# The high part of a LayerNorm's transposed rows is made by ScalarE from PSUM, half by half, instead of by a VectorE cast

**Trace summary.** One profiled execution on the slowest core, in us unless ns is written; L12 is line 12 of the kernel. 1 busy time (PEld: TensorE's weight loads), 2 busy tenths in 40 slices (PEclk: granted clock), 3 DMA queues, 4 the chain that ended last, 5 costly groups with the idle time before them and its releaser, 6 DMA issues.

```text
span 227.2 us, 5526 instructions; the slowest of 8 cores (224.2 to 227.2 us)
## 1 busy us (share of the span) xinstructions
PE 211.4 (93%) x1410; PEld 188.7 (83%) x1410; DVE 170.8 (75%) x381; ACT 143.7 (63%) x302; POOL 144.3 (64%) x222
## 2 busy tenths in 40 slices
PE   6399997899789999999999899999999999999795
PEld 5299885698778999999998588998888999978595
DVE  2155666999999969688946978999999978795522
ACT  4347646568658667686846457588778765764261
POOL 1027759987968968656970994368998866083500
PEclk9859889999999999999999999999999999999999
DMA  4983998365473442437110047826632122000000
GB/s 97 303 261 117 241 197 314 127 199 216 123 251 114 144 162 97 170 113 229 50 50 0 0 136 202 259 81 155 155 131 95 15 82 87 10 0 0 3 0 23
DMA packets 9245, 28.44 MB, mean 125 GB/s; under 512 B 1152, under 2 KB 1920, under 8 KB 9216
## 3 DMA queue, kind: packets, MB, share of 16 engines
q1 hardware_dynamic: 9216, 28.10, 40.2%
HBM read 27.96 MB, written 0.13 MB: 124 GB/s over the span
## 4 chain that ended last, share of the span: by engine, by line
PE 78%; DVE 9%; issue 5%; DMA 3%; ACT 2%; SPq 1%; POOL 0%; DVEq 0%; ACTq 0%; POOLq 0%
PE cmix_ps L1020 18%; PE scores_ps L888 17%; PE g_ps L888 8%; PE x_ps L1031 7%; PE pT_ps L993 7%; PE q_bank L888 6%; PE pT_ps L888 4%; PE cmix_ps L888 4%; DMA raw_vo<-weights 3%; PE pT_ps L1001 1%; PE q_bank L914 1%; PE pT_ps L1193 1%; PE x_ps L888 1%; DVE cT_raw L685 1%; PE g_ps L1091 1%
## 5 line engine op out<-in xcount | busy, mean ns | idle before, releaser
L330 POOL TENSOR_TENSOR w_kq_parts<-raw_kq,w_kq_parts 128x256 fp32r<-128x256 f32 x72 | 51.1, 741 | 28.9 <-ACT w_kq_parts L437 28.9
L330 POOL TENSOR_TENSOR w_vo_parts<-raw_vo,w_vo_parts 128x256 fp32r<-128x256 f32 x72 | 54.1, 782 | 16.4 <-ACT w_vo_parts L437 16.4
L1020 PE MATMUL cmix_ps<-probsT,c_parts 128*128 128x256 f32 x384 | 49.8, 284 | 0.1
L1020 PEld LDWEIGHTS cmix_ps<-probsT,c_parts 128*128 128x128 f32 x384 | 47.5, 191 | 0.4 <-issue 0.3
L465 ACT ACTIVATE cT_raw<-scores_ps,softmax_stats 128x512 f32<-128x512 f32 x33 | 22.7, 689 | 10.9 <-DVE softmax_stats L672 9.9
L480 ACT ACTIVATE probsT<-pT_ps 128x512 fp32r<-128x512 f32 (+1 forms) x34 | 18.5, 585 | 12.2 <-PE pT_ps L993 12.0
L663 DVE TENSOR_REDUCE softmax_stats<-scores_ps 128x1 f32<-128x512 f32 x33 | 22.4, 680 | 1.7 <-PE scores_ps L888 1.5
L437 ACT ACTIVATE w_kq_parts<-raw_kq 128x1024 fp32r<-128x1024 f32 x18 | 19.1, 1063 | 4.8 <-DMA raw_kq<-weights 3.8
L694 DVE TENSOR_TENSOR probsT<-pT_ps,probsT 128x512 fp32r<-128x512 f32 (+1 forms) x34 | 21.3, 665 | 1.0 <-ACT probsT L480 0.2
L993 PE MATMUL pT_ps<-ident,cT_raw 128*128 128x128 f32 x132 | 19.4, 276 | 2.2 <-DVE cT_raw L685 0.9
L888 PE MATMUL scores_ps<-kS,qS 128*128 128x512 f32 x66 | 18.8, 405 | 1.3 <-ACT qS L446 1.3
(11 more groups left out here) (131 smaller groups left out, 423.7 us busy)
## 6 DMA issues: line engine op xcount, KB each, us to landing
raw_vo<-weights SPq DMA_DIRECT2D x19, 512.0 KB, 3.9
raw_kq<-weights SPq DMA_DIRECT2D x18, 512.0 KB, 5.5
pair_rows_sb<-pair_rows SPq DMA_DIRECT2D x16, 384.0 KB, 4.9
raw_kq<-weights SPq DMA_DIRECT2D x2, 256.0 KB, 4.5
cT_raw<-cT SPq DMA_DIRECT2D x1, 512.0 KB, 9.2
c_raw<-c_rows SPq DMA_DIRECT2D x1, 512.0 KB, 7.8
stage_bias<-stage_bias_rows SPq DMA_DIRECT2D x3, 128.0 KB, 5.4
xT_raw<-xT SPq DMA_DIRECT2D x1, 128.0 KB, 2.3
```

The source lines that it names most:

```text
L330: ins = nc.gpsimd.tensor_tensor(wS[half][:, s, LO, at], raw[half][:, n % RAW_SLOTS, at], wS[half][:, s, HI, at].bitcast(F32), ALU.subtract)
L1020: ins = nc.tensor.matmul(cmix_ps[:, j], cS[:, s, c, j * P:(j + 1) * P], probsT[:, part, c], start=(c == 0 and (part, s) == (HI, LO)), stop ...
```

**Timings so far.**

- time, median of 3 runs: 228.51 us (227.43 to 231.21)
- the profiled execution's own time: 228.71 us
- span of the slowest core in it (core 7): 227.2 us
- spans of the 8 cores: 224.2 to 227.2 us
- TensorE matmul busy: 211.4 us, 93%
- VectorE busy: 170.8 us, 75%
- GpSimd busy: 144.3 us, 64%
- ScalarE busy: 143.7 us, 63%

**Reference program.**

```python
def _L1_xattn_ref(x, xf_1, xf_2, ...):          # xf_1 = xf_2 = ctx_2048, fp32, 16 heads of 128
    h = _layer_norm(x, ln1_scale, ln1_offset)
    x = x + _cross_attention(h, xf_1, wq1, ...)
    h = _layer_norm(x, ln2_scale, ln2_offset)
    x = x + _cross_attention(h, xf_2, wq2, ...)
    h = _layer_norm(x, ln_mlp_scale, ln_mlp_offset)
    return x + gelu(h @ w_fc1 + b_fc1) @ w_fc2 + b_fc2

x = _L0_xattn_ref(x, ctx_2048, ...)             # x + alpha * attention(x, ctx) @ w_o, one head
x = _L1_xattn_ref(x, ctx_2048, ctx_2048, ...)
```

**Modification.** ScalarE makes the high part of each half straight from PSUM, by an Identity activation with the offset as bias and the scale as factor. VectorE makes the full value of the other half meanwhile (second half first), and the two swap; the halves now lie in two PSUM banks. The cast is gone. The low part waits for both. After the power operation GpSimd waits until VectorE has normalized the rows. In ScalarE's queue the new step stands, at the first LayerNorm, between the key copies 4 and 5 of layer 0; at the second ahead of key copy 7 of layer 1; at the third behind the Gelu's warm-up.

```diff
-        lnT_ps = x_ps[:, 0]
+        lnT_ps = (x_ps[:, 0, 0], pT_ps[:, 0, 0])
...
             def ln_rstd(k):
                 pool.wait_ge(var_ready, k + 1)
                 nc.gpsimd.tensor_tensor(rstd[:], var[:], minus_half[:], ALU.pow).then_inc(rstd_ready, 1)
+                pool.wait_ge(xn_ready, k + 1)
...
+            def normalized_hi(k):
+                act.wait_ge(lnT_done, k + 1)
+                for c in range(DC):
+                    if c:
+                        act.wait_ge(h_full_ready, 2 * k + 1)
+                    nc.scalar.activation(hT[:, HI, c], lnT_ps[c], ACT.Identity, bias=ln_vec(k, 1, c), scale=ln_vec(k, 0, c)).then_inc(h_hi, 1)
...
             split_hi(5, 0)
             keys_hi(0, 4)
+            normalized_hi(0)
             keys_hi(0, 5)
             split_hi(1, 1)
...
                 if l + 1 < LAYERS:
                     for k in range(5, 2 * KEY_PAIRS[l + 1] - 4):
+                        if k == 2 * KEY_PAIRS[l + 1] - 5:
+                            normalized_hi(l + 1)
                         keys_hi(l + 1, k)
                 else:
                     nc.scalar.activation(warm[:], ones[:, 0:1], ACT.Gelu)
+                    normalized_hi(LAYERS)
...
                 dve.wait_ge(lnT_done, k + 1)
-                for c in range(DC):
-                    ins = nc.vector.tensor_scalar(h_full[:, c], lnT_ps[:, c], ln_vec(k, 0, c), ln_vec(k, 1, c), ALU.mult, ALU.add)
-                link(ins)
-                nc.vector.tensor_copy(hT[:, HI], h_full).then_inc(h_hi, 1)
-                dve.wait_ge(h_hi, k + 1)
+                for c in (1, 0):
+                    if c == 0:
+                        dve.wait_ge(h_hi, 2 * k + 1)
+                    nc.vector.tensor_scalar(h_full[:, c], lnT_ps[c], ln_vec(k, 0, c), ln_vec(k, 1, c), ALU.mult, ALU.add).then_inc(h_full_ready, 1)
+                dve.wait_ge(h_full_ready, 2 * k + 2)
+                dve.wait_ge(h_hi, 2 * k + 2)
                 nc.vector.tensor_tensor(hT[:, LO], h_full, hT[:, HI].bitcast(F32), ALU.subtract).then_inc(h_lo, 1)
...
-                    pe.wait_ge(h_hi, l + 1)
+                    pe.wait_ge(h_hi, 2 * l + 2)
...
-                    ins = nc.tensor.transpose(lnT_ps[:, c], xn[:, c * P:(c + 1) * P], ident[:])
+                    ins = nc.tensor.transpose(lnT_ps[c], xn[:, c * P:(c + 1) * P], ident[:])
...
             for half in range(2):
                 pe.wait_ge(w_lo[half], DOWN_BLOCK)
-            pe.wait_ge(h_hi, LAYERS + 1)
+            pe.wait_ge(h_hi, 2 * LAYERS + 2)
```

More of the change, by code:

```diff
@@ L212, in build_program @@
                              "t_lo", "c_lo", "first_term_ready", "mix_ready", "x_lo", "x_added", "stage_bias_used"))
-        warm_ready, var_ready, xn_ready, h_hi, h_lo, gelu_lo, result_ready = (
-            sem(s) for s in ("warm_ready", "var_ready", "xn_ready", "h_hi", "h_lo", "gelu_lo", "result_ready"))
+        warm_ready, var_ready, xn_ready, h_hi, h_full_ready, h_lo, gelu_lo, result_ready = (
+            sem(s) for s in ("warm_ready", "var_ready", "xn_ready", "h_hi", "h_full_ready", "h_lo", "gelu_lo", "result_ready"))
         q_done, qT_done, vo_done, cvo_done, g_done, k_done, s_done, t_done, bc_done, c_done, x_done, o_done, lnT_done, up_done, down_done = (
```

**After the run.** Change in run time: +3.8%.

The changed kernel takes 237.73 us (236.82 to 247.72, 4 runs) against 228.27 us of the kernel before (4 runs): the ratio is 1.038, with a 95% interval of 1.032 to 1.044. It is 3.8% slower, where 229.9 us with a range up to 231.8 was forecast. Ratios are taken from executions in which no die was disturbed, so that they can differ slightly from the quotient of the medians, and for the change without GpSimd's wait, where four of eight executions had a disturbed die, single values are given instead of an interval.

The account below looks back on a forecast made before the run. TensorE (93% busy) was taken to bound the kernel; the three LayerNorms' 1.9 - 0.7 + 0.4 = +1.6 us on the profiled core, about +1.4 overall on 228.5, gave 229.9 us, range 227.8 to 231.8.

Parts of the forecast that it names:

- That TensorE bounds the kernel: Whole kernel: TensorE is 93% busy, so a change at the three LayerNorms pays or costs only where TensorE waits.
- The first LayerNorm: ScalarE's high part queues behind weight block 5's split: first queries 3.1 us later, partly absorbed, net about +1.9 us.
- The second LayerNorm: Normalization falls from 0.74 to about 0.35 us, keys begin 0.4 earlier, the 0.27 cast wait goes: -0.7 us.
- The third LayerNorm: GpSimd's last weight split moves behind the normalization, ending about 216.3; TensorE waits before the MLP's products: +0.4 us.
- The sum: All three LayerNorms: 1.9 - 0.7 + 0.4 = +1.6 us on the profiled core, about +1.4 on 228.5: 229.9 us.
- The way to the other side: Block 5 lands early on slow cores too: 228.2 us, or 227.6 if the third LayerNorm's split does not bind.
- The range: Whole kernel's time: 227.8 to 231.8 us around 229.9; chance of slower by over 2% was 0.05.

**Why the prediction was wrong.**

The main cause of the slowdown is that GpSimd's new wait leaves TensorE idle for 1.26 us ahead of the MLP, and the granted clock then falls to half on some of the eight cores for the rest of the kernel. With that wait alone added to the kernel before, the time was 235.28 us against 229.5, a ratio of 1.027 (1.018 to 1.037), out of the change's 1.038; with five more fill products laid over the gap in the changed kernel no core fell. The rest is the first LayerNorm's, where ScalarE's new step stands behind a DMA.

- That TensorE bounds the kernel and the change pays or costs only where TensorE waits: right, but it was applied to the length of the waits and not to what follows them.
- The first LayerNorm, forecast as queries 3.1 us later and a net of +1.9 us: the first half was right. The queries started at 35.05 us on the slowest core, against 31.91 us on the slowest core before, because the step stands behind a split whose DMA landed at 32.67; with the step ahead of that split they start by 31.67 on all cores. The net was mis-sized. The first scores came 4.45 us later (41.93 against 37.48), since TensorE, after 3.44 us idle, ran at a granted clock of 0.50 from 36 to 40 us: the queries took 2.10 us for 1.04 and the next keys 2.77 for 1.70. With GpSimd's wait taken out of the changed kernel, the place of the step was worth 3.5 us: 231.92 us with the step behind the DMA, a single value, and 228.39 us with it ahead. Against the kernel before at least 2.3 us were left (231.8 to 231.9 us against 229.5), and that this lies near the 1.9 of the forecast is luck, as the clock was not in it and a gain of the halves elsewhere is taken off.
- The second LayerNorm, forecast as -0.7 us: right. From the power operation to the queries 3.68 us became 2.91 (122.95 to 125.86 on core 2), 0.77 less. The normalization beside an idle GpSimd took 0.41 us and not the 0.35 of the forecast (core 7 before against core 2 after).
- The third LayerNorm, forecast as "+0.4 us": this is the step that failed. Its mechanism, the last weight split pushed behind the normalization and TensorE waiting for it, was right. The delay itself was 0.85 us (4.51 us from the power operation to the MLP, 3.66 before): the split starts 1.28 us behind the start of the power operation instead of 0.51 (the forecast put it at 1.11), it takes 2.98 us for 2.85, and TensorE starts 0.25 us behind its end, for which the forecast had 0.1. But the larger part was missing from the sum: the step had TensorE's idle time cost its own length and nothing behind it. With 1.26 us idle, TensorE fell to 0.50 on four of eight cores, and on the slowest of them the MLP and the store took 15.8 us for 11.2, 4.6 us more. The time is that of the slowest core, so half of the cores falling is enough.
- The sum kept every duration as read before the change and had no term for the clock. On the slowest core the span grew by 8.6 us: 4.45 at the first scores, less 1.60 regained up to the third transposes (partly other cores' differences, since core 0 is set against core 7), 1.16 from there to the MLP, and 4.6 in the MLP. The half clock is the 4.6 in the MLP, and it is in the first 4.45 too: the queries and the two keys behind them took 1.06, 1.07 and 0.65 us longer.
- The way to the other side, a block that lands early on all slow cores: it did not come about. In the profiled execution seven of eight cores idled at least 1.18 us for ScalarE's step, or 1.01 us for the eighth, and the loss at the third LayerNorm does not hang on the DMA. (Its second time, 227.6 us, is a slip: 228.5 less 0.7 is 227.8.)
- The range ended at 231.8 us, under every run of the change (236.82 at the lowest). It was drawn from delays; it had no case in which a wait changes the rate of all that comes behind it.

The first edits to undo are thus plain: with ScalarE's step ahead of the weight split and without GpSimd's wait, the kernel took 228.39 us against 229.55 for the kernel before beside it, ratio 0.996 (0.992 to 0.999), so ScalarE's halves beside VectorE are a small gain and the two orders around them are the whole loss.

**What to carry to other kernels.**

Fill products on TensorE are sized to the wait that they cover: a change that lengthens such a wait has to be met with as much fill, or its price can be the wait and then the half clock behind it, here 0.85 and 4.6 us. Look for who else must finish before the engine goes on; the fast path here (the high part, ready at 218.21 us, while the split ended at 219.76) was not what ended the wait. And a new step in an in-order queue has the arrival time of all that stands ahead of it, so place it ahead of whatever waits for a DMA.

**What the runs showed of the hardware.**

- Gaps of 1.25 to 1.32 us of TensorE ahead of the MLP, with 0.88 to 0.92 us idle 2.0 us earlier, lowered the granted clock on 13 of 24 cores (4, 3 and 6 of 8), and the other 11 had the same gaps and did not fall. In the four profiles without that gap and in the one with it filled, none of 40 cores fell there; 32 of these 40 had one gap of 1.22 to 1.24 us ahead of the transposes instead, with 512-column products behind it. Which cores fall could not be told from the rows. The Trainium skill's page "TensorE: Matmul & The Clock Gate", Part 1, says that a monitor of TensorE's activity sets the clock to one of two values, 1.2 or 2.4 GHz; by its levels these windows agree, 0.50 and 1.00. The kernel before also showed means of 0.81 to 0.88 from 30 to 35 us on its eight cores, and 0.81 on cores 0 to 3 until 40 us, which is neither.
- At the first LayerNorm of the changed kernel, core 6 idled 1.01 us and core 2 1.18 us and both kept 1.00, while core 0 idled 3.44 us and showed 0.50 until about 40 us. Over the four profiles with the step behind the DMA, the 11 cores that idled 1.20 us or less ahead of the queries kept 1.00 from 35 to 40 us, and the 21 that idled 1.54 us or more showed means of 0.50 to 0.72. The length of the gap alone does not decide: with the early step and no wait, core 4 idled 1.76 us ahead of its first scores at 37.63 us and kept 1.00.
- VectorE's normalization of 128x256 took 0.74 us beside GpSimd's work and 0.41 us while GpSimd waited. The other way round, the low part's subtraction, with two inputs in SBUF, took 0.43 us beside an idle GpSimd and 0.80 us beside the split which the wait had pushed there. The Trainium skill's "GPSIMD Engine Reference", section Specifications, says that the two engines share their SBUF interfaces, and by that rule the trace agrees. GpSimd's wait so moved the contention from one operation to another.
